# The first large weight load ahead of the token layout and the rows, a probability tile for every sequence, and a new call order

### Which function is being tuned?

```python
# layer 0: cross attention to ctx, 32 query heads, 8 key heads of width 8
q = x @ Wq + bq;  k = ctx @ Wk + bk;  v = ctx @ Wv + bv
attn = softmax(q @ k.T / sqrt(8) + mask)
x = layernorm((attn @ v) @ Wo + bo + x) * gamma + beta
# layer 1: RWKV block, 32 heads of width 8, state from ctx's first rows
xn = layernorm(x) * ln1_w + ln1_b;  sx = shift(xn) - xn
xxx = tanh((xn + sx * maa_x) @ maa_w1) @ maa_w2        # five mixes
x5 = xn + sx * (maa_stack + xxx)
w = exp(-exp(time_decay + tanh(x5[1] @ decay_w1) @ decay_w2))
r, k, v = x5[3] @ Wr.T, x5[0] @ Wk.T, x5[2] @ Wv.T;  g = silu(x5[4] @ Wg.T)
for t in tokens:                                        # per head, 8 x 8 state
    out[t] = r[t] @ (u * k[t] v[t] + s);  s = k[t] v[t] + w[t] * s
x = x + (groupnorm(out) * gn_w + gn_b) * g @ Wo.T
xn2 = layernorm(x) * ln2_w + ln2_b;  sx2 = shift(xn2) - xn2
rr = sigmoid((xn2 + sx2 * maa_r) @ Wr.T)
x = x + rr * (square(relu((xn2 + sx2 * maa_k) @ Wk.T)) @ Wv.T)
```

### What does the change do?

SyncE issues the load `w1a_in` ahead of the token layout of x of group 0 (`load_xt(0)`, 256 KB) and of the rows bo, gamma and beta (384 KB over all partitions), instead of behind them. The probabilities of a group get one tile that holds all four sequences (before: two tiles, used in turn), with maxima for all four, and the wait of `masked` on `tr_mm` goes. The lists of calls of TensorE, VectorE, ScalarE and GpSimd have the same calls in a new order. The core of the diff, with the whole lists of TensorE and GpSimd and the first part of VectorE's and ScalarE's:

```diff
@@ -127,7 +127,7 @@
         for i in range(GROUPS):
 
             wide = arena(f"wide{i}",
-                         [("kbd", 2 * GROUP), ("q2", NB * P), ("prob0", 2 * GROUP), ("prob1", 2 * GROUP),
+                         [("kbd", 2 * GROUP), ("q2", NB * P), ("prob", 2 * NB * GROUP),
...
-            t["mx"] = sb(f"mx{i}", 4 * KV)
+            t["mx"] = sb(f"mx{i}", 2 * NB * KV)
...
-            t["prob"] = [t["prob0"], t["prob1"]]
...
@@ -209,10 +208,10 @@
 
         def scores(t, b, gp):
 
-            return t["prob"][b % 2][:, gp * GROUP:(gp + 1) * GROUP]
+            return t["prob"][:, (2 * b + gp) * GROUP:(2 * b + gp + 1) * GROUP]
 
         def maxima(t, b, gp):
-            n = 2 * (b % 2) + gp
+            n = 2 * b + gp
             return t["mx"][:, n * KV:(n + 1) * KV]
 
         def now(ap):
@@ -306,9 +305,9 @@
             load_w0(AT["wo"], AT["wo"] + W0_COLS["wo"], "wo_in")
             sp.dma_start(cst[:, P:CONST_COLS], consts[:, P:CONST_COLS]).then_inc(S["cst2_in"], 16)
             load_rows(0)
+            load_w1(0, AT["wr"], "w1a_in")
             load_xt(0)
             sp.dma_start(rowv_sb[:, :], rowv.broadcast_to([P, 3 * E])).then_inc(S["rows_in"], 16)
-            load_w1(0, AT["wr"], "w1a_in")
             load_rows(1)
             load_xt(1)
             load_w1(AT["wr"], AT["fv"] + W1_COLS["fv"], "w1b_in")
@@ -395,8 +394,8 @@
                 else:
                     pe.wait_ge(S["pt_ev"], n)
                 for p in range(4):
-                    at = gp * GROUP + p * P
-                    last = nc.tensor.transpose(T[i]["bank"][2][:, p * P:(p + 1) * P], T[i]["prob"][b % 2][:, at:at + P],
+                    last = nc.tensor.transpose(T[i]["bank"][2][:, p * P:(p + 1) * P],
+                                               scores(T[i], b, gp)[:, p * P:(p + 1) * P],
                                                C["ident"])
                 last.then_inc(S["tr_mm"], 1)
 
@@ -645,19 +644,19 @@
-            warm(0, 5); v_proj(0); k_proj(0); q_proj(0); qk(0, 0); k_proj(1); q_proj(1); tr(0, 0, 0); qk(0, 1)
-            tr(0, 0, 1); v_proj(1); tr(0, 1, 0); pv(0, 0); tr(0, 1, 1); centerw(0); tr(0, 2, 0); qk(1, 0)
-            tr(0, 2, 1); pv(0, 1); tr(0, 3, 0); pv(0, 2); tr(0, 3, 1); tr(1, 0, 0); qk(1, 1); pv(0, 3)
-            tr(1, 0, 1); wo(0, 0); wo(0, 1); tr(1, 1, 0); tr(1, 1, 1); pv(1, 0); tr(1, 2, 0); pv(1, 1)
+            warm(0, 5); k_proj(0); v_proj(0); q_proj(0); qk(0, 0); q_proj(1); k_proj(1); tr(0, 0, 0); qk(0, 1)
+            v_proj(1); tr(0, 0, 1); tr(0, 1, 0); pv(0, 0); tr(0, 1, 1); qk(1, 0); pv(0, 1); tr(0, 2, 0)
+            centerw(0); tr(0, 2, 1); qk(1, 1); tr(0, 3, 0); pv(0, 2); tr(0, 3, 1); tr(1, 0, 0); pv(0, 3)
+            tr(1, 0, 1); wo(0, 0); wo(0, 1); tr(1, 1, 0); pv(1, 0); tr(1, 1, 1); tr(1, 2, 0); pv(1, 1)
             tr1(0, 0); tr1(0, 1); tr(1, 2, 1); w1mm(0); tr(1, 3, 0); pv(1, 2); tr(1, 3, 1); w2mm(0, 0)
-            w2mm(0, 1); w2mm(0, 2); w2mm(0, 3); pv(1, 3); w2mm(0, 4); wo(1, 0); wo(1, 1); dec1(0); v1mm(0)
-            k1mm(0); r1mm(0); dec2(0); vrep(0, 0); vrep(0, 1); tr1(1, 0); tr1(1, 1); gmm(0); w1mm(1); vrep(0, 2)
-            w2mm(1, 0); w2mm(1, 1); w2mm(1, 2); w2mm(1, 3); rukmm(0); w2mm(1, 4); v1mm(1); dec1(1); vrep(0, 3)
-            k1mm(1); r1mm(1); vrep(1, 0); vrep(1, 1); dec2(1); gmm(1); acc(0, 0); vrep(1, 2); wob(0, 0)
-            acc(0, 1); wob(0, 1); varg(0, 0); vrep(1, 3); varg(0, 1); rukmm(1); wob(1, 0); wo1(0, 0); wo1(0, 1)
-            acc(1, 0); acc(1, 1); tr2(0, 0); varg(1, 0); wob(1, 1); tr2(0, 1); varg(1, 1); fkmm(0, 0); wo1(1, 0)
-            frmm(0, 0); wo1(1, 1); fvmm(0, 0); tr2(1, 0); fkmm(0, 1); frmm(0, 1); tr2(1, 1); fvmm(0, 1)
-            fkmm(1, 0); frmm(1, 0); fkmm(1, 1); fvmm(1, 0); frmm(1, 1); fvmm(1, 1)
+            w2mm(0, 1); pv(1, 3); w2mm(0, 2); w2mm(0, 3); wo(1, 0); wo(1, 1); dec1(0); v1mm(0); k1mm(0); r1mm(0)
+            tr1(1, 0); w2mm(0, 4); tr1(1, 1); vrep(0, 0); vrep(0, 1); dec2(0); w1mm(1); vrep(0, 2); w2mm(1, 0)
+            w2mm(1, 1); w2mm(1, 2); w2mm(1, 3); gmm(0); w2mm(1, 4); vrep(0, 3); dec1(1); v1mm(1); k1mm(1)
+            r1mm(1); rukmm(0); vrep(1, 0); vrep(1, 1); dec2(1); gmm(1); vrep(1, 2); wob(0, 0); acc(0, 0)
+            wob(0, 1); acc(0, 1); varg(0, 0); vrep(1, 3); varg(0, 1); rukmm(1); wob(1, 0); wo1(0, 0); wob(1, 1)
+            acc(1, 0); acc(1, 1); tr2(0, 0); varg(1, 0); varg(1, 1); wo1(0, 1); fkmm(0, 0); wo1(1, 0); tr2(0, 1)
+            wo1(1, 1); frmm(0, 0); fvmm(0, 0); tr2(1, 0); fkmm(0, 1); tr2(1, 1); frmm(0, 1); fvmm(0, 1)
+            fkmm(1, 0); frmm(1, 0); fkmm(1, 1); frmm(1, 1); fvmm(1, 0); fvmm(1, 1)
@@ -693,8 +692,6 @@
                 if b == 0 and gp == 0:
                     dve.wait_ge(D["m_in"][i], 16)
                 dve.wait_ge(S["qk_mm"], n + 1)
-                if b >= 2:
-                    dve.wait_ge(S["tr_mm"], n - 3)
                 v.tensor_tensor(heads(scores(T[i], b, gp)), heads(score_bank(2 * (b % 2) + gp)[:, :]),
                                 T[i]["mk"][:, b * L:(b + 1) * L].unsqueeze(1).broadcast_to([P, KV, L]), ALU.add)\
                     .then_inc(S["masked"], 1)
@@ -874,25 +871,25 @@
-            v_ev(0); k_ev(0); kbdf(0, 0); masked(0, 0, 0); maxf(0, 0, 0); masked(0, 0, 1); masked(0, 1, 0)
-            maxf(0, 0, 1); masked(0, 1, 1); maxf(0, 1, 0); maxf(0, 1, 1); masked(0, 2, 0); maxf(0, 2, 0)
-            masked(0, 2, 1); k_ev(1); maxf(0, 2, 1); kbdf(1, 0); masked(0, 3, 0); masked(0, 3, 1); maxf(0, 3, 0)
-            maxf(0, 3, 1); v_ev(1); o_ev(0, 0); masked(1, 0, 0); maxf(1, 0, 0); masked(1, 0, 1); o_ev(0, 1)
-            masked(1, 1, 0); masked(1, 1, 1); maxf(1, 0, 1); maxf(1, 1, 0); o_ev(0, 2); maxf(1, 1, 1)
-            masked(1, 2, 0); maxf(1, 2, 0); o_ev(0, 3); masked(1, 2, 1); maxf(1, 2, 1); residual0(0, 0)
-            spread0(0, 0); residual0(0, 1); ugf(0, 0); spread0(0, 1); x0f(0, 0); ugf(0, 1); spread1(0, 0)
-            x0f(0, 1); o_ev(1, 0); spread1(0, 1); normal1(0, 0); normal1(0, 1); masked(1, 3, 0); maxf(1, 3, 0)
-            masked(1, 3, 1); maxf(1, 3, 1); o_ev(1, 1); shift1(0); xxxp(0); xxgp(0); o_ev(1, 2); mixes(0, 0)
-            mixes(0, 1); o_ev(1, 3); mixes(0, 2); add_x0(0); residual0(1, 0); spread0(1, 0); residual0(1, 1)
-            spread0(1, 1); decp(0); ugf(1, 0); ugf(1, 1); x0f(1, 0); x0f(1, 1); spread1(1, 0); spread1(1, 1)
-            normal1(1, 0); normal1(1, 1); outer(0, 0); scan(0, 0); shift1(1); outer(0, 1); ggate(0); mixes(1, 0)
-            mixes(1, 1); mixes(1, 2); outer(0, 2); bonusf(0); scan(0, 1); outer(0, 3); scan(0, 2); scan(0, 3)
...
+            k_ev(0); kbdf(0, 0); v_ev(0); masked(0, 0, 0); maxf(0, 0, 0); masked(0, 0, 1); masked(0, 1, 0)
+            masked(0, 1, 1); maxf(0, 0, 1); maxf(0, 1, 0); maxf(0, 1, 1); masked(0, 2, 0); masked(0, 2, 1)
+            k_ev(1); maxf(0, 2, 0); kbdf(1, 0); masked(0, 3, 0); masked(0, 3, 1); maxf(0, 2, 1); maxf(0, 3, 0)
+            o_ev(0, 0); maxf(0, 3, 1); masked(1, 0, 0); masked(1, 0, 1); masked(1, 1, 0); masked(1, 1, 1)
+            maxf(1, 0, 0); maxf(1, 0, 1); o_ev(0, 1); masked(1, 2, 0); v_ev(1); masked(1, 2, 1); maxf(1, 1, 0)
+            o_ev(0, 2); maxf(1, 1, 1); masked(1, 3, 0); maxf(1, 2, 0); o_ev(0, 3); maxf(1, 2, 1)
+            residual0(0, 0); spread0(0, 0); residual0(0, 1); spread0(0, 1); ugf(0, 0); ugf(0, 1); x0f(0, 0)
+            x0f(0, 1); o_ev(1, 0); spread1(0, 0); spread1(0, 1); normal1(0, 0); normal1(0, 1); maxf(1, 3, 0)
+            masked(1, 3, 1); maxf(1, 3, 1); shift1(0); o_ev(1, 1); xxxp(0); xxgp(0); o_ev(1, 2); mixes(0, 0)
+            mixes(0, 1); o_ev(1, 3); add_x0(0); mixes(0, 2); residual0(1, 0); residual0(1, 1); spread0(1, 0)
+            spread0(1, 1); ugf(1, 0); decp(0); ugf(1, 1); x0f(1, 0); x0f(1, 1); spread1(1, 0); spread1(1, 1)
+            normal1(1, 0); normal1(1, 1); outer(0, 0); outer(0, 1); shift1(1); scan(0, 0); mixes(1, 0)
+            mixes(1, 1); outer(0, 2); mixes(1, 2); scan(0, 1); ggate(0); outer(0, 3); scan(0, 2); scan(0, 3)
...
@@ -1111,21 +1108,21 @@
-            q_ev(0, 0); q_ev(0, 1); q_ev(0, 2); q_ev(0, 3); expo(0, 0, 0); q_ev(1, 0); q_ev(1, 1)
-            pt_ev(0, 0, 0); expo(0, 0, 1); q_ev(1, 2); q_ev(1, 3); expo(0, 1, 0); pt_ev(0, 0, 1); expo(0, 1, 1)
-            pt_ev(0, 1, 0); expo(0, 2, 0); rcpf(0, 0); pt_ev(0, 1, 1); expo(0, 2, 1); pt_ev(0, 2, 0)
-            expo(0, 3, 0); pt_ev(0, 2, 1); rcpf(0, 1); pt_ev(0, 3, 0); expo(0, 3, 1); expo(1, 0, 0); rcpf(0, 2)
-            pt_ev(0, 3, 1); pt_ev(1, 0, 0); expo(1, 0, 1); rcpf(0, 3); expo(1, 1, 0); pt_ev(1, 0, 1)
-            expo(1, 1, 1); wcf(0); expo(1, 2, 0); pt_ev(1, 1, 0); rsqrt0(0, 0); pt_ev(1, 1, 1); rsqrt0(0, 1)
-            rcpf(1, 0); rsqrt1(0, 0); expo(1, 2, 1); rsqrt1(0, 1); pt_ev(1, 2, 0); xn1f(0, 0); xn1f(0, 1)
-            pt_ev(1, 2, 1); expo(1, 3, 0); rcpf(1, 1); expo(1, 3, 1); xxxe(0); xxge(0); pt_ev(1, 3, 0); xxxf(0)
-            rcpf(1, 2); pt_ev(1, 3, 1); xxgf(0); rcpf(1, 3); mixb(0, 3); mixb(0, 4); dece(0); rsqrt0(1, 0)
...
```

(64 more changed lines are left out.)

### Where does the old version spend its time?

The page is one execution under the profiler, slowest core; times in us unless marked ns, Lnnn a source line. Parts: engine busy times, 40 slices in busy tenths (PEclk is TensorE's granted clock), DMA queues, the critical chain, the costliest instruction groups (busy, mean ns, idle before and its releaser), DMA issues.

```text
span 117.9 us, 2695 instructions; the slowest of 8 cores (115.0 to 117.9 us)
## 1 busy us (share of the span) xinstructions
PE 103.5 (88%) x1018; PEld 75.7 (64%) x1018; DVE 88.6 (75%) x175; ACT 71.0 (60%) x182; POOL 70.5 (60%) x81
## 2 busy tenths in 40 slices
PE   6967889688987879989999999979999997999990
PEld 5565667475855657667867787657354644888960
DVE  0023499957989985189927999999999997988632
ACT  1302149826978897994789686133713808849940
POOL 8004099883799935039951579999999920250070
PEclk9999999999999999999999999999999999999999
DMA  2999999940000000000000000000000000000022
GB/s 41 190 278 281 341 217 262 314 165 21 6 3 3 6 3 0 6 0 0 0 0 6 0 0 0 0 0 6 0 0 0 3 0 3 6 0 0 0 88 90
DMA packets 3469, 6.88 MB, mean 58 GB/s; under 512 B 896, under 2 KB 1920, under 8 KB 3200
## 3 DMA queue, kind: packets, MB, share of 16 engines
q1 hardware_dynamic: 2880, 6.17, 18.3%
q10 hardware_dynamic: 576, 0.54, 2.0%
HBM read 6.18 MB, written 0.52 MB: 57 GB/s over the span
## 4 chain that ended last, share of the span: by engine, by line
PE 53%; DMA 14%; DVE 12%; ACT 7%; issue 5%; SPq 5%; DVEq 0%; ACTq 0%
PE bank L323 48%; DMA w_sb<-w 14%; DVE wide L820 7%; PE bank L399 4%; ACT wide L918 1%; PE bank L438 1%; DVE wide L811 1%; ACT small L926 1%; DVE wide L825 1%; PE bank L611 1%; ACT small L928 1%; SPq L278 1%; DVE small L710 1%; SPq L286 1%; ACT wide L1067 1%
## 5 line engine op out<-in xcount | busy, mean ns | idle before, releaser
L323 PE MATMUL bank<-mid,w_sb 128*128 128x256 f32 (+3 forms) x160 | 27.2, 355 | 0.7 <-ACT mid L992 0.7
L323 PEld LDWEIGHTS bank<-mid,w_sb 128*128 128x128 f32 (+2 forms) x160 | 21.9, 183 | 5.9 <-issue 2.4
L1150 POOL TENSOR_TENSOR wide<-wide,mx 128x512 f32<-128x512 f32 x16 | 16.9, 1066 | 9.4 <-DVE mx L705 9.3
L1242 POOL TENSOR_TENSOR wide<-small,wide 128x1024 f32<-128x1024 f32 x7 | 16.7, 2401 | 3.8 <-DVE wide L820 3.8
L820 DVE TENSOR_TENSOR_SCAN wide<-bank,wide 128x512 f32<-128x512 f32 x16 | 18.4, 1204 | 0.3 <-ACT bank L1071 0.2
L323 PE MATMUL bank<-w_sb,mid 128*128 128x256 f32 x64 | 16.0, 388 | 0.0
L698 DVE TENSOR_TENSOR wide<-bank,mk 128x512 f32<-128x512 f32 x16 | 10.7, 684 | 5.1 <-PE bank L323 5.0
L323 PEld LDWEIGHTS bank<-w_sb,mid 128*128 128x128 f32 x64 | 11.3, 190 | 3.9 <-issue 1.8
L1260 POOL TENSOR_TENSOR mid<-mid,xn 128x512 f32<-128x512 f32 x8 | 9.8, 1225 | 6.2 <-DVE mid L787 5.9
L912 ACT ACTIVATE wide<-wide 128x512 f32<-128x512 f32 x16 | 10.0, 630 | 4.5 <-POOL wide L1150 4.5
L918 ACT COPY wide<-bank 128x512 f32<-128x512 f32 x16 | 9.2, 582 | 4.0 <-PE bank L399 3.9
(11 more groups left out here) (118 smaller groups left out, 195.9 us busy)
## 6 DMA issues: line engine op xcount, KB each, us to landing
w_sb<-w SPq DMA_DIRECT2D x1, 1536.0 KB, 18.4
w_sb<-w SPq DMA_DIRECT2D x1, 1120.0 KB, 16.9
small<-cT SPq DMA_DIRECT2D x2, 256.0 KB, 7.2
small<-xT SPq DMA_DIRECT2D x2, 256.0 KB, 8.3
w_sb<-w SPq DMA_DIRECT2D x2, 256.0 KB, 9.1
xb<-xtok SPq DMA_DIRECT2D x2, 256.0 KB, 12.6
out<-mid SPq DMA_DIRECT2D x4, 128.0 KB, 1.7
rowv_sb<-rowv SPq DMA_DIRECT2D x1, 384.0 KB, 13.1
```

Source lines behind the costliest of these rows:

```text
L323: return nc.tensor.matmul(out, lhsT, rhs, start=start, stop=stop, skip_group_check=True)
L1150: g.tensor_tensor(p, p, maxima(T[i], b, gp).unsqueeze(2).broadcast_to([P, KV, L]), ALU.subtract)\
L1242: g.tensor_tensor(a, for_both_columns(T[i]["r1"]), a, ALU.mult).then_inc(S["rsp"], 1)
```

### How fast was the old version?

| what | before |
|---|---|
| time, median of 3 runs | 118.93 us (118.14 to 118.95) |
| the profiled execution's own time | 119.69 us |
| its span on the core shown | 117.9 us |
| spans of the 8 cores | 115.0 to 117.9 us |
| TensorE busy | 103.5 us (88%) |
| VectorE busy | 88.6 us (75%) |
| ScalarE busy | 71.0 us (60%) |
| GpSimd busy | 70.5 us (60%) |
| mean granted TensorE clock of the core shown | 1.000 |

### What was predicted before the run?

The prediction took the chain through the second weight block's first large load to stall TensorE, ScalarE and VectorE, with TensorE and VectorE full later: 118.9 - 1.6 - 0.2 = 117.1 us, 8 chances in 10 of 115.3 to 119.2.

### What happened to the run time?

The edit cost 0.88% of the run time.

The changed kernel took 119.96 us (median of 7 runs, 119.49 to 120.71), the kernel before, run beside it, 118.95 us (7 runs, 118.14 to 119.47): a ratio of 1.0088, with an interval of 1.0045 to 1.0131. It is slower by about 1 us. A second timing of the same changed kernel, beside the experiments, gave 119.49 us against 119.50 us, a ratio of 1.003 [0.9994, 1.0066]. In some executions of any kernel here the cores of one die show a lower granted clock and the time is some per cent longer; the ratios and the averages of spans leave these executions out, the medians don't, so that a ratio can differ a little from the quotient of its medians.

What follows compares the result with a forecast made beforehand.

Steps and rivals of the forecast that it cites:

- The wait of 1.6 us for the large load goes whole.: Ahead of the centring product of the value weights: TensorE's idle 1.64 us, waiting for the second weight block's load, vanishes; 1.6 us won.
- The load lands about 2.3 us earlier, at 21.8 us: Second weight block's first large load: 256 KB and 384 KB leave its front, about 2.3 us at 281 GB/s; lands near 21.8.
- Tiles for all probabilities: 0.: Attention: extra probability tiles remove waits before the third and fourth mask additions, where no idle time was seen; counted 0.
- The earlier scores of group 1: 0.2 us.: Attention: the new order starts group 1's scores sooner and moves VectorE's mask additions ahead of maxima; 0.2 us won.
- "The matrix products and scans keep their number and sizes, so an earlier start passes to the end, and nothing more is won.": Later part, with TensorE busy 60 to 70 us and VectorE 70 to 80: earlier start reaches the end; no further gain.
- The strongest way to the other side: Group 1's last scores precede group 0's transposes, delaying group 0's output: 1.6 us eaten, as much lost; 120.5 us; slower over 1%: 0.14.
- VectorE busy all of 70 to 80 us.: Later part of the kernel: VectorE is full throughout this window, given as support for an earlier start passing to the end.

### Why was the prediction wrong?

The forecast was 117.1 us, faster by 1.5%; the kernel took 119.96 us beside 118.95 for the kernel before, a ratio of 1.0088 [1.0045, 1.0131], slower.

The main cause: the new order of the second half costs each core about 1.4 us, and the removal of the load's wait gives 1.7 to 2.3 us back on only three cores of eight. From the end of the first query products to VectorE's last product the kernel before takes 101.9 us on a core that doesn't wait for the load and 103.6 to 104.2 on one that does; the changed one takes 103.3 on nearly all. With the new first half and load kept, and before's order from the first mix products on, that stretch was 101.86 us and the kernel took 118.45 us, 0.9926 [0.9891, 0.9961] of before. So the loss is in that part of the order, shown by a run. The largest piece in it is read from the rows and was not tried by itself: four calls of mix products, each on 32 rows, used to stand together on TensorE and took 1.17 us; a product of the attention was put between the second and the third, and now each half takes 1.14 us. Between the first product of group 0's mixing and the first spread of v of group 1, TensorE does the same products in 35.06 us instead of 33.79, busy 33.74 instead of 32.37 and idle for 1.32 instead of 1.42. Of these 1.37 us of extra busy time 1.1 fall on the small mix products, which take 4.2 us there instead of 3.1.

The steps of the prediction, one by one:

- *The wait of 1.6 us for the large load goes whole.* Right on the core that was read: no idle time stood ahead of the centring product in the changed kernel. Wrong as a price for the kernel. On four of the eight cores of the kernel before, the centring product ended at 22.3 to 22.6 us with no wait at all, on three at 24.9 to 25.3 us. With the load moved alone the kernel took 118.65 us against 119.36, 0.9943 [0.9910, 0.9976]: 0.7 us, not 1.6. And the later place of the centring product would have taken the same wait away: with all else changed and the load back in its old place, the time was 0.9992 [0.9962, 1.0023] of before, no different from the changed kernel's 1.003 [0.9994, 1.0066].
- *The load lands about 2.3 us earlier, at 21.8 us, by the bytes taken from ahead of it.* Too small: issued at 6.48 us and landed 11.5 us later, it was there at 18.0 us on the slowest core, 6.1 us earlier than the 24.1 us of before. It changed nothing in the time, as the centring product there starts only at 26.54 us.
- *Tiles for all probabilities: 0.* Borne out as far as it was tested: tiles and new first half together moved the stretch up to the first mixing product from 33.12 to 33.05 us.
- *The earlier scores of group 1: 0.2 us.* The same number answers it: under 0.1 us, within that 0.07.
- *"The matrix products and scans keep their number and sizes, so an earlier start passes to the end, and nothing more is won."* This is the step that failed. Number and sizes stayed, the sum of TensorE's busy time did not. A window with TensorE busy for 10.00 of 10.00 us was taken to mean that its work is a fixed amount. But products of 32 rows ran side by side or not according to their neighbours in the list, and the window is full either way. The prediction priced the new order in the first half and gave the second half's none.
- *The strongest way to the other side*, scores of group 1 holding up group 0's output, at 120.5 us. The time was near that, but not for this reason: the first half didn't lose anything. That the time came near this figure is luck; the loss came from a place that was not looked at.
- *VectorE busy all of 70 to 80 us.* True before and after, and no proof that it set the end. With the first spreads of v, which VectorE's first outer product waits for, put back 1.1 us earlier, and then with VectorE's wait before its first scan removed too, the middle stage stayed at 35.08 us; but in both kernels TensorE also stood still for a new 0.94 us ahead of group 1's first mixing product, so VectorE's part in the loss stays open. The table load ahead of ScalarE's copy of r, put back alone, was worth 0.3 us of the 1.4 (103.02 instead of 103.3); the late plus-one of the decay, added to that, nothing.

The Trainium skill, "TensorE: Matmul & The Clock Gate", section "The mechanism" under "Part 3: Packing small matmuls", says that products at different row groups of the array overlap, so that a set lasts about as long as one of them plus some 4 ns for each further one. The trace agrees in kind: 16 products of 32 rows in 1.17 us, where 8 take 1.14.

What stays open: how much of the 1.4 us comes back when the parted mix products alone are joined again, what VectorE's late first spread and late decay cost beside them, and what the last 0.2 us, behind the first spread of group 1, come from.

### What carries over to other kernels?

A reordering can change what the same products cost: before calling an engine's work fixed, look for small products that now run side by side, by busy time against count times mean, and look whether such calls can stay adjacent in the list. When a call is put back, look for a new wait on the other engines before reading a null result as an acquittal: two runs here gave 35.08 us again, each with 0.94 us of a hole that the edit had opened. Price a wait by the profile of every core, not of the slowest alone; if half the cores don't have it, most of it won't come back. And cut two traces at the same events rather than at round times: here that showed 1.27 us in one stage whose length repeats to 0.03 us, where the timed difference was 0.3 to 0.9%.
